# Turning raw rows in a graph kernel's first stage, with the norm moved into the weights and behind the projection

### What is the reference?

```python
def gnn(x, edge_vals, Wp, bp, W1, b1, W2, b2, src, dst):   # x is already normalized
    h = relu(x @ Wp.T + bp)
    hp = h ** 2
    agg = segment_sum(edge_vals[:, None] * hp[src], dst, num_segments=N) ** 0.5
    return h @ W1.T + b1 + agg @ W2.T + b2

x = x + gnn(layernorm(x), edge_weight, ...)      # layernorm: (x - mean) / sqrt(var + eps)
x = x + ffn(layernorm(x), ...)                   # attention over edges, top 2 of 4 experts
```

### Which lines change?

- The sums of the projection weights' columns are made once, and their mean is taken off the weights, which stands for the rows' mean. TensorE turns raw rows two groups ahead of the projection; ScalarE copies both halves into one of two buffers.
- The projected rows are copied, turned back, and scaled on VectorE by each row's inverse deviation, with the bias added; ScalarE applies ReLU in place and squares in a second pass. Statistics are made group by group.
- The gather's source indices, targets and weights come in already turned by the host, in place of 24 turns and their copies on the chip.
- The projected rows are kept unturned in `h_all`; the base outputs turn them again, pair by pair, during the gather stage (`turn_h`, `keep_h`), and the steps of a pair are spread over other steps of it.
- The zero fills stand behind the stores of the squares in SyncE's queue. GpSimd no longer copies the projected rows.

Cut to its core:

```diff
...
-            sp.dma_start(g_src[0:GG, :], gsrc).then_inc(ge_in, 16)
+            sp.dma_start(wp_sb[:, :, :], WpT.rearrange("(k p) f -> p k f", p=P)).then_inc(wp_in, 16)
             sp.dma_start(g_dst[0:GG, :], gdst).then_inc(ge_in, 16)
-            sp.dma_start(g_w[0:GG, :], gw).then_inc(ge_in, 16)
             for g in range(NG):
                 sp.dma_start(x_all[:, g * GT:(g + 1) * GT, :],
-                             x[g * GN:(g + 1) * GN, :].rearrange("(t p) d -> p t d", p=P)
-                             ).then_inc(x_ld[0 if g < X_FIRST else 1], 16)
-            sp.dma_start(wp_sb[:, :, :], WpT.rearrange("(k p) f -> p k f", p=P)).then_inc(par_in, 16)
-            sp.dma_start(bp_sb[:, :], bp.rearrange("(p a) -> p a", a=1)).then_inc(par_in, 16)
+                             x[g * GN:(g + 1) * GN, :].rearrange("(t p) d -> p t d", p=P)).then_inc(x_in[g], 16)
+                if g == 0:
+                    sp.dma_start(bp_sb[:, :], bp.partition_broadcast(P)).then_inc(bp_in, 16)
+            sp.dma_start(g_cols[:, 0, :].bitcast(I32), gsrcT).then_inc(cols_in, 16)
+            sp.dma_start(g_cols[:, 2, :], gwT).then_inc(cols_in, 16)
+            sp.dma_start(g_dstT, gdstT).then_inc(rel_in, 16)
...

+            sp.dma_start(b12[:, 0, :], b1.rearrange("(a d) -> a d", a=1)).then_inc(bias_in, 16)
+            sp.dma_start(b12[:, 1, :], b2.rearrange("(a d) -> a d", a=1)).then_inc(bias_in, 16)
+
+            with sp.Fori(0, NG) as g:
+                sp.wait_ge(hb_ev, g + 1)
+                sp.dma_start(hp_tab[bass.ds(g * GN, GN), :].rearrange("(t p) f -> p t f", p=P),
+                             hp_sb[:, :, :]).then_inc(hp_out, 16)
+
             sp.wait_ge(zero_rdy, 1)
             zero_reps = EF * HEADS // P // 256
             sp.dma_start(adst_edge[0:EF, :].rearrange("(p r t) h -> p r (t h)", p=P, r=zero_reps),
@@ -360,14 +367,6 @@
                          zeros[:, 0:(TRASH - NP) * HEADS // P]).then_inc(zero_out, 16)
             sp.dma_start(carry_tab[0:NP, :].rearrange("(p t) c -> p t c", p=P),
                          no_edge[:, :].unsqueeze(1).broadcast_to([P, NT, CR])).then_inc(zero_out, 16)
-            sp.wait_ge(cols_ev, 3)
-            sp.dma_start(b12[:, 0, :], b1.rearrange("(a d) -> a d", a=1)).then_inc(bias_in, 16)
-            sp.dma_start(b12[:, 1, :], b2.rearrange("(a d) -> a d", a=1)).then_inc(bias_in, 16)
-
-            with sp.Fori(0, NG) as g:
-                sp.wait_ge(hb_ev, g + 1)
-                sp.dma_start(hp_tab[bass.ds(g * GN, GN), :].rearrange("(t p) f -> p t f", p=P),
-                             hp_sb[:, :, :]).then_inc(hp_out, 16)
...
-            with pool.Fori(0, NG) as g:
-                pool.wait_ge(h_ev, g + 1)
-                pool.tensor_copy(hT[:, bass.ds(g * GN, GN)], h_now).then_inc(hT_cp, 1)
...
-            pool.wait_ge(cols_ev, 3)
+            pool.wait_ge(cols_in, 32)
...
-            for n, cols in enumerate((srcT, relT, wT)):
-                act.wait_ge(ge_tp, n + 1)
...
-                op.then_inc(cols_ev, 1)
             act.wait_ge(consts, 1)
-            act.wait_ge(par_in, 16 * N_PAR)
-            act.wait_ge(ln_mv, 1)
-            first, rest = slice(0, X_FIRST * GT), slice(X_FIRST * GT, NT)
-            nc.scalar.activation(sd_x[:, first], mv_x[:, first, 1], ACT.Sqrt, bias=eps[:, :]).then_inc(ln_sd, 1)
+
+            def deviations_x(g):
+                tiles = slice(g * GT, (g + 1) * GT)
+                act.wait_ge(ln_mv, g + 1)
+                nc.scalar.activation(sd_x[:, tiles], mv_x[:, tiles, 1], ACT.Sqrt, bias=eps[:, :]).then_inc(ln_sd, 1)

             def keep_rows(g):

                 act.wait_ge(tp_done, g + 1)
-                after(act, h_mm, g)
-                nc.scalar.activation(xnT[:, 0, :].rearrange("p (t n) -> p t n", n=P),
-                                     flat[:, 0:GN].rearrange("p (t n) -> p t n", n=P),
-                                     ACT.Copy).then_inc(tp_ev, 1)
-
-            def relu(g):
+                after(act, h_mm, g - 1)
+                for k in range(KD):
+                    op = nc.scalar.activation(xnT[:, g % 2, k, :], flat[:, 1024 * k:1024 * k + GN], ACT.Copy)
+                op.then_inc(tp_ev, 1)
+
+            def keep_z(g):
+
                 act.wait_ge(h_mm, g + 1)
-                after(act, hT_cp, g)
                 after(act, hb_mm, g)
-                nc.scalar.activation(h_now.rearrange("p (b n) -> p b n", b=2), ps[:, 4:6, 0:HN],
-                                     ACT.Relu, bias=bp_sb[:, :]).then_inc(h_ev, 1)
+                nc.scalar.activation(z_now.rearrange("p (b n) -> p b n", b=2), ps[:, 4:6, 0:HN], ACT.Copy).then_inc(z_ev, 1)

             def squares(g):

-                act.wait_ge(hb_mm, g + 1)
+                act.wait_ge(hb_v, g + 1)
+                group = h_all[:, g * GT:(g + 1) * GT, :].rearrange("p t f -> p (t f)")
+                nc.scalar.activation(group, group, ACT.Relu).then_inc(h_rl, 1)
+                act.wait_ge(h_rl, g + 1)
                 after(act, hp_out, 16 * g)
-                nc.scalar.activation(hp_sb[:, :, :].rearrange("p t f -> p (t f)"), flat[:, 6 * 512:6 * 512 + GN],
-                                     ACT.Square).then_inc(hb_ev, 1)
+                nc.scalar.activation(hp_sb[:, :, :].rearrange("p t f -> p (t f)"), group, ACT.Square).then_inc(hb_ev, 1)
...
             keep_rows(0)
-            relu(0)
+            deviations_x(0)
             keep_rows(1)
-            squares(0)
-            relu(1)
-            keep_rows(2)
-            squares(1)
-            act.wait_ge(ln_mv, 2)
-            nc.scalar.activation(sd_x[:, rest], mv_x[:, rest, 1], ACT.Sqrt, bias=eps[:, :]).then_inc(ln_sd, 1)
-            with act.Fori(2, NG - 1) as g:
-                relu(g)
-                keep_rows(g + 1)
+            for g in range(NG):
+                keep_z(g)
+                if g + 2 < NG:
+                    keep_rows(g + 2)
+                if g + 1 < NG:
+                    deviations_x(g + 1)
                 squares(g)
-            relu(NG - 1)
-            squares(NG - 1)
+
+            def keep_h(p):
+
+                act.wait_ge(ht_tp, p + 1)
+                after(act, bs_mm, p)
+                w = min(2, NT - 2 * p) * P
+                nc.scalar.activation(hTb[:, 0:w], ps[:, 5, 0:w], ACT.Copy).then_inc(ht_ev, 1)
...
+            for n in range(PAIRS + 2):
+                if n < PAIRS:
+                    keep_h(n)
+                if n:
+                    keep_base_features(n - 1)
+                if n <= PAIRS:
+                    keep_base(n)
...
+            pe.wait_ge(wp_in, 16)
+            for k in range(KD):
+                mm = nc.tensor.matmul(ps[:, 4, 0:P], ones[:, :], wp_sb[:, k, :], start=(k == 0), stop=(k == KD - 1))
+            mm.then_inc(wp_mm, 1)
+
+            def turn_rows(g):
+                pe.wait_ge(x_in[g], 16)
+                after(pe, tp_ev, g)
+                for t in range(GT):
+                    for k in range(KD):
+                        mm = nc.tensor.transpose(ps[:, 2 * k + t // 4, (t % 4) * P:(t % 4 + 1) * P],
+                                                 x_all[:, g * GT + t, k * P:(k + 1) * P], ident[:, :])
+                mm.then_inc(tp_done, 1)
+
+            def project(g):
+
+                pe.wait_ge(tp_ev, g + 1)
+                after(pe, z_ev, g)
+                for h in range(2):
+                    for k in range(KD):
+                        mm = nc.tensor.matmul(ps[:, 4 + h, 0:HN], wp_sb[:, k, :], xnT[:, g % 2, k, h * HN:(h + 1) * HN],
+                                              start=(k == 0), stop=(k == KD - 1))
+                mm.then_inc(h_mm, 1)
+
+            def turn_back(g):
+                pe.wait_ge(z_ev, g + 1)
+                after(pe, hb_v, g)
+                for t in range(GT):
+                    mm = nc.tensor.transpose(ps[:, 6 + t // 4, (t % 4) * P:(t % 4 + 1) * P],
+                                             z_now[:, t * P:(t + 1) * P], ident[:, :])
+                mm.then_inc(hb_mm, 1)
+
+            turn_rows(0)
+            turn_rows(1)
+            pe.wait_ge(wp_rdy, 1)
+            for g in range(NG):
+                project(g)
+                if g + 2 < NG:
+                    turn_rows(g + 2)
+                turn_back(g)
+            pe.wait_ge(hb_v, NG)
...
             pe.wait_ge(par_in, 16 * N_PAR)
-            pe.wait_ge(ge_ev, 2)
-            pe.wait_ge(cols_ev, 3)
...
+                pe.wait_ge(ht_ev, p + 1)
                 for t in pair_tiles(p):
                     at = ps[:, 4, (t % 2) * D:(t % 2 + 1) * D]
-                    nc.tensor.matmul(at, hT[:, t * P:(t + 1) * P], w1_sb[:, :], start=True, stop=False)
+                    nc.tensor.matmul(at, hTb[:, t % 2 * P:(t % 2 + 1) * P], w1_sb[:, :], start=True, stop=False)
                     mm = nc.tensor.matmul(at, ones[0:1, :], b12[:, 0, :], start=False, stop=True)
                 mm.then_inc(bs_mm, 1)

+            def turn_h(p):
+
```

(181 more changed lines are left out.)

### Where does the old version spend its time?

The page is one execution under the profiler, slowest core; times in us unless marked ns, Lnnn a source line. Parts: engine busy times, 40 slices in busy tenths (PEclk is TensorE's granted clock), DMA queues, the critical chain, the costliest instruction groups (busy, mean ns, idle before and its releaser), DMA issues.

```text
span 2412.5 us, 23734 instructions
## 1 busy us (share of the span) xinstructions
PE 1533.1 (64%) x6884; PEld 1109.5 (46%) x6884; DVE 1167.1 (48%) x3464; ACT 368.3 (15%) x625; POOL 1672.9 (69%) x1750
## 2 busy tenths in 40 slices
PE   3665566665445444543769899999999999600023
PEld 2454455554434444433645566656565656400013
DVE  7476667566678899842661212121212121212278
ACT  2200000000000000000242223232323232200012
POOL 1477777777777777777477777777777777777550
PEclk9756767667556666655789999999999999855556
DMA  8131111111122222111352222222222222271255
GB/s 220 57 98 54 51 53 51 52 52 53 53 61 56 54 55 62 53 51 51 81 158 47 54 47 53 47 53 47 53 47 53 47 53 47 69 247 23 31 181 219
DMA packets 144600, 174.51 MB, mean 72 GB/s; under 512 B 61248, under 2 KB 113484, under 8 KB 144391
## 3 DMA queue, kind: packets, MB, share of 16 engines
q0 software_dynamic: 55424, 65.19, 12.8%
q1 hardware_dynamic: 72615, 66.29, 8.9%
q10 hardware_dynamic: 16480, 42.08, 5.1%
HBM read 114.64 MB, written 59.31 MB: 72 GB/s over the span
## 4 chain that ended last, share of the span: by engine, by line
POOL 68%; issue 23%; DVE 3%; PE 2%; DMA 1%; SPq 1%; ACT 0%; POOLq 0%; DVEq 0%; ACTq 0%
POOL ring L489 33%; POOL big_h L530 32%; POOL big_h L550 2%; POOL adst_edge L520 2%; DVE big_x L1669 1%; PE ps L803 1%; SPq L337 1%; DMA big_t<-y_tab 1%; PE ps L947 1%; PE ps L793 0%; DVE big_t L1133 0%; DVE st L1097 0%; DMA big_h<-rec_tab,e_idx 0%; DVE big_h L1523 0%; PE ps L877 0%
## 5 line engine op out<-in xcount | busy, mean ns | idle before, releaser
L489 POOL DMA_INDIRECT ring<-hp_tab,g_cols x832 | 794.7, 955 | 270.6 <-issue 265.7
L530 POOL DMA_INDIRECT big_h<-src_tab,s_src x800 | 765.7, 957 | 243.8 <-issue 243.8
L877 PE MATMUL ps<-ring 128*128 128x128 f32 x1664 | 380.8, 422 | 494.8 <-issue 381.0
L877 PEld LDWEIGHTS ps<-ring 128*128 128x128 f32 x1664 | 355.2, 325 | 512.5 <-issue 471.3
L994 PE MATMUL ps<-big_x 128*112 128x256 f32 x1792 | 438.7, 388 | 0.0
L1506 DVE TENSOR_TENSOR big_h<-big_h 128x128 f32<-128x128 f32 x25 | 7.8, 311 | 791.8 <-DMA big_h<-src_tab,s_src 791.8
L982 PE MATMUL ps<-big_t,big_x 128*128 (+1 forms) x896 | 361.6, 558 | 29.7 <-ACT big_x L678 20.4
L994 PEld LDWEIGHTS ps<-big_x 128*112 128x112 f32 x1792 | 303.6, 177 | 93.4 <-issue 21.1
L982 PEld LDWEIGHTS ps<-big_t,big_x 128*128 128x128 f32 x896 | 170.3, 195 | 188.6 <-issue 179.9
L1187 DVE TENSOR_SCALAR ring<-iota_row,g_cols 128x128 f32<-128x128 f32 x832 | 224.4, 367 | 1.6 <-issue 1.0
L678 ACT ACTIVATE big_x<-ps,b1m 128x448 f32<-128x448 f32 x224 | 135.3, 634 | 128.7 <-PE ps L982 127.5
(11 more groups left out here) (303 smaller groups left out, 1359.2 us busy)
## 6 DMA issues: line engine op xcount, KB each, us to landing
y_tab<-ring ACTq DMA_DIRECT2D x14, 1792.0 KB
ring<-hp_tab,g_cols POOLq DMA_INDIRECT x832
big_h<-src_tab,s_src POOLq DMA_INDIRECT x800
big_t<-y_tab SPq DMA_DIRECT2D x6, 2048.0 KB, 10.8
rec_tab<-big_h SPq DMA_DIRECT2D x25, 384.0 KB
big_x<-x SPq DMA_DIRECT2D x7, 896.0 KB, 12.2
big_x<-x_tab ACTq DMA_DIRECT2D x1, 6272.0 KB, 33.4
big_t<-y_tab ACTq DMA_DIRECT2D x3, 2048.0 KB, 23.9
```

Of the source, the lines that this page charges most:

```text
L489: pool.indirect_dma_start(out=g_ring[:, g % 2, j, :], out_offset=None, in_=hp_tab, in_offset=bass.IndirectOffsetOnAxis(ap=srcT[:, g, j:j + ...
L530: pool.indirect_dma_start(out=rec_in[:, s, j, :], out_offset=None, in_=src_tab, in_offset=bass.IndirectOffsetOnAxis(ap=s_src[:, c * CH + j ...
L877: mm = nc.tensor.matmul(ps[:, s, 0:P], g_ring[:, s, j, :], oh_ring[:, s, j, :], start=(j == 0), stop=(j == ET - 1))
```

### How long did it take before?

| what | value |
|---|---|
| median of 3 runs | 2418.7 us (2410.24 to 2420.15) |
| the profiled execution | 2414.22 us, span 2412.5 us |
| busy share of the span | PE 64%, VectorE 48%, ScalarE 15%, GpSimd 69% |
| chain that ended last | POOL 68% (L489 33%, L530 32%), issue 23%, DVE 3%, PE 2%, DMA 1% |
| last projection ends; squares of the last group end; first gather | 88.06; 91.10; 95.17 us |
| projections of the first groups in the chain | 4.88, 6.23, then 3.27 us each |
| late statistics in the chain (L1097 and L1098) | three batches from 47.65 to 56.62 us |
| VectorE's copy of a turned half; TensorE's turning back of a group | 1.10; 1.00 us |
| load of a group's rows (`big_x<-x`), issue to landing | 12.2 us median |
| first and last gather of L489 start | 95.2 and 1154.6 us |
| busy from 96 to 620 us | VectorE 350.85 of 524 us, GpSimd 393.75 us |

### What happened to the run time?

New time over old: 0.9899, so faster.

The changed kernel takes 2393.01 us (median of 4 runs, 2390.47 to 2394.95) against 2419.15 us for the kernel before: a ratio of 0.9899, 95% interval 0.9874 to 0.9925. The profiled execution took 2394.95 us, span 2393.2 us. Busy shares hardly move (PE 64%, VectorE 48%, ScalarE 16%, GpSimd 70%), and GpSimd keeps 69% of the chain that ended last; what moved is where its first gather stands.

The account below looks back on a forecast made before the run. GpSimd's 832 back-to-back gathers were taken to set the end. Projections ending near 61 us plus a 10 us tail start gathers near 71 instead of 95.17 us, saving 24 us: 2394 us predicted, range 2382 to 2408.

Parts of the forecast that it names:

- the main step: GpSimd's gather stage: first gather near 71 us instead of 95.17, 24 us saved, the end moving by the same amount.
- A stage that starts earlier should move the end by the same amount: GpSimd's 832 back-to-back gathers: starting them 24 us earlier ends the kernel that much earlier, nothing expected back.
- The strongest way to the other side: Gather stage: each pair's longer chain makes GpSimd wait 1.1 us in 50 steps, 55 us in all; kernel 2450 us.
- The first projection can start near 19 us: Kernel start: rows land near 10 us, then turning 3.2 us, two copies of 0.92 us and handovers; an estimate.
- Six more groups of about 6.0 us, end near 61 us: Projection loop after the first projection ends near 25 us: TensorE needs 5.8 us a group, ScalarE about 6.0.
- So the copy leaves TensorE's path: Projection loop: turning raw rows two groups ahead takes the copy off TensorE's path, leaving 5.8 us a group.
- The tail gains 2.0 + 0.92, so 10 us: Last projection to first gather: 7.1 us before, lengthened by scaling 2.0 and a second ScalarE pass 0.92, to 10 us.
- The zero fills now meet the first gathers, which two ring halves cover: Start of the gather stage: the moved zero fills overlap the first gathers, and two ring halves cover them.

### Why was the prediction right?

The prediction was 2394 us (2382 to 2408), the kernel takes 2393.01 us, and the main step held. That it came within 1 us is partly luck: the end of the projections was forecast 3.3 us too late and the tail 1.5 us too short, which cancel in part, and the kernel before itself read 2413 to 2419 us in three comparisons.

**The main cause.** The kernel is bound behind its first stage by 832 gathers on GpSimd, 958 ns each, which start when the table of squares is complete. The change lets the first gather start at 69.2 us instead of 95.2, and the end moves by the same 26 us. It does so because two gates are gone: the first projection, which stood behind all parameters and the statistics of three groups, starts at 19.1 instead of 40.1 us, and the late statistics no longer stand in one batch between the projections. It also needs a free queue for the early stores: with the zero fills alone put ahead of them again, the first gather came 13.5 us later and the kernel took 2402.35 us. With the two gates put back, and all else of the change kept, the first gather came at 97.0 us and the kernel took 2416.35 us (ratio to the kernel before 1.0011, 1.0002 to 1.0021). The parameter wait alone took it to 87.1 us and 2409.81 us, the batch alone to 79.2 us and 2400.48 us.

**"A stage that starts earlier should move the end by the same amount": right.** Over seven kernels whose first gather lay between 69 and 97 us, the time moved with it within 2 us. The gather stage itself took 1059.4 us before and 1062.2 after; GpSimd waited for nothing but its own issue in both. With the turns and copies added for each pair of tiles it took 1059.7 us when the parameter wait was put back, without them 1061.2 us in the kernel before with that wait narrowed, so they cost nothing that can be seen. In the two profiled executions the span shrank by only 19.3 us (2412.5 to 2393.2), as the gather stage took 2.8 us more and what stands behind it 3.9 us more. Over the eight profiled executions these parts vary from 1059.4 to 1063.9 and from 1256.6 to 1261.8 us, with the two earliest starts near the top; that a few us are given back is not excluded, but the medians don't show it. The strongest way to the other side, a wait of 1.1 us in 50 steps, did not happen.

**"The first projection can start near 19 us": right (18.88 in the timeline).** This term carries 21.0 of the 26 us. The first rows landed by 8.1 us (issued at 1.8, 6.3 us to landing), not near 10; TensorE turns them from 9.9 us on, behind the weights' column sums, which wait for VectorE's constants until 8.8 us. In the kernel before, loading weights and bias first and waiting for nothing else brought the first gather only from 95.2 to 91.4 us (2413.7 us, ratio 0.9990, 0.9981 to 1.0000), because the rows of three groups and their statistics, to 27.6 us, stood right behind. That the early start needs raw rows is argued, not shown. By an estimate from the old trace's times (constants done at 8.8 us, then one group's statistics 3.0, square root with its table load 1.6, reciprocal 0.3, scaling 2.4, turning 3.2 and copy 1.1 us) normalized rows could reach the first projection between 20 and 21 us, if one group were waited for instead of three and the row of window bases came later, as in the changed kernel. No run tried that.

**"Six more groups of about 6.0 us, end near 61 us": right, a little long.** The first projection ended at 22.8 us, not 25, since it took 3.87 us and not the slow 6.23; the groups take 5.75 us each once they run, with one stop while the first store lands (5.15 us; the last store of the kernel before took 2.97); the last projection ends at 57.68 us.

**"So the copy leaves TensorE's path": true, but not what pays.** The prediction named turning two groups ahead as a source. With rows turned one group ahead the period grew to 6.62 us and the first projection came 2.6 us earlier; the first gather came at 70.8 us instead of 69.2, and the time was 2393.57 us. The steady period of 5.75 us is set by ScalarE's loop, not TensorE: copy 0.90, turn back 1.00, scaling 1.90, ReLU 0.95, squares 0.95, and handovers. The old period was 5.98 us, so the steady groups gained little; the 9.4 us gained between the first and the last projection lie, by the old chain, in the batch of statistics (47.65 to 56.62 us) and in the projection of 6.23 us behind it, at a granted clock of 0.52; the batch put back into the changed kernel cost 10.0 us.

**"The tail gains 2.0 + 0.92, so 10 us": short by 1.5 us.** It took 11.54 us. The rest is the 0.83 us for which the last copy waits behind the squares of the group before, and a last store of 3.70 instead of 2.97 us.

**"The zero fills now meet the first gathers, which two ring halves cover": no cost shown.** What the prediction missed is that moving them was needed. With the fills ahead of the stores again the first gather came at 82.7 us and the kernel took 2402.35 us: SyncE was held until 42.23 us, when the first squares had been ready since 28.6. In the kernel before the same order cost nothing there, as its first store began only at 48.46 us. So the parts' worths don't add up to the whole: a part that costs 13.5 us here was, by that trace, worth nothing in the old order.

What stays open, beside the share of the raw rows, is how much the host's turning of the indices brought; it was not tried alone. Its 24 turns and six copies ended at 20.6 us in the old trace, ahead of the old gate at 31.1, and the kernel with both gates put back shows no net gain from it behind such gates (2416.35 us).

### What carries over to other kernels?

When one long, evenly paced stage ends the chain, read the whole prologue as its start time: list the gates ahead of the first work in order of time, and price the removal of one by the next gate behind it (3.7 us here for the parameter wait in the old order, 17.9 us once the wait for the statistics behind it was gone). An operation that commutes, like a norm moved behind a projection, can let work start on data as it lands; compare it first with waiting for a smaller piece, which was not tried here. A queue that is free when the old first store comes may be held when an earlier one comes, so check bulk transfers ahead of it in the same queue.

### What was unexpected of the hardware?

- A DMA of 1 KB can hold its issuing engine. Behind zero fills of 2048, 30 and 980 KB, the issue of a bias load took SyncE 7.21 us; with the fills behind it, the same load (L354) took 0.29 us. The Trainium skill, "DMA: Bandwidth & Descriptors", section "Issuing engines are not separate DMA queues", calls the time to initiate a DMA usually small relative to the DMA itself; here it was longer than the 2.7 us in which a store of 448 KB lands (median), and a store of finished squares stood behind it.
- TensorE paid for a long wait afterwards. Behind waits of 8.70 and 13.67 us the next turn back took 1.75 and 1.76 us instead of 0.98, and the next projection 4.60 and 4.39 us instead of 3.02; the granted clock was 0.62 and 0.64 of full speed on the mean of these stretches, so between its levels of 1.2 and 2.4 GHz, and 1.00 behind that projection. So such a stop cost some 2.2 to 2.4 us above its length.
- A cast of 128x128 elements on VectorE took 5.42 us, from 2.23 to 7.65 us, beside a fill of 128x6400 on GpSimd that took 5.43 us and ended with it; a cast of 104x1024 elements later took 0.66 us. It stands in both kernels, and in the changed kernel's chain, ahead of its first matmul. The Trainium skill, "SBUF — State Buffer", section "Who interferes with whom", says that a cast in a two-port mode and a GpSimd instruction take turns on one pair of ports for the whole instruction; the trace agrees in the joint end. No run moved the fill.
